# Masking the neighbour attention by a bf16 identity matmul into PSUM instead of in VectorE's maximum pass

### Which function is being tuned?

```python
B, N, C = x.shape                              # 64, 249, 64
adj = _knn_adjacency(x, 32)                    # True at each row's 32 nearest other tokens
q, k, v = jnp.split(x @ Wqkv, 3, axis=-1)      # 8 heads of 64
dots = jnp.einsum('bhnd,bhmd->bhnm', q, k) * SCALE
dots = jnp.where(adj[:, None, :, :], dots, -jnp.inf)
attn = jax.nn.softmax(dots, axis=-1)
out = jnp.einsum('bhnm,bhmd->bhnd', attn, v)
return out.transpose(0, 2, 1, 3).reshape(B, N, 512) @ Wout + bout
```

### Which lines change?

The mask is kept in bf16, and TensorE itself puts it into PSUM: ahead of the scores of a step it multiplies an identity in bf16 by the mask (498 columns, once for each of the two heads), which starts the accumulation, and the scores are added to it (`start=False`). VectorE's fused pass (add mask, minimum of the negated sum, write `Z`) becomes one plain negated maximum over both tiles of a head, straight from PSUM, with nothing written but the maxima. ScalarE's exponential reads PSUM in place of `Z`. So the banks of `pS` are held until the exponentials are done (before: until the maxima), and TensorE waits for the mask ahead of the first scores of a pair.

```diff
+        ident16 = st.sb("ident16", [128, 128], BF16)
-        mask = st.sb("mask", [PT, 2, 2, 2, T])
+        mask16 = st.sb("mask16", [PT, 2, 2, 2, T], BF16)
-        Z = st.sb("Z", [PT, 2, 2, 2, T])
@@ TensorE, scores
                     if s == 0:
+                        pe.wait_ge(*mask_ready.after(n))
                         pe.wait_ge(*qk_ready.after(n))
-                    pe.wait_ge(*max_ready.after(n, 2 * (s - 2) + 1))
+                    pe.wait_ge(*exp_ready.after(n, 2 * (s - 2) + 1))
                     st.held(pe)
+                    for c in range(2):
+                        pe.matmul(pS[:, 2 * (s % 2) + c, 0:2 * T], ident16[0:PT, 0:PT],
+                                  mask16[:, u, b, :, :].rearrange("p t n -> p (t n)"), start=True, stop=True)
                     for t in range(2):
                         for c in range(2):
                             r = slice(c * D, (c + 1) * D)
                             ins = pe.matmul(pS[:, 2 * (s % 2) + c, t * T:(t + 1) * T],
-                                            qT[r, u, hp, b, t * OFF:t * OFF + PT], kT[r, u, b, :], start=True,
-                                            stop=True, tile_position=(c * D, 0))
+                                            qT[r, u, hp, b, t * OFF:t * OFF + PT], kT[r, u, b, :], start=False,
+                                            stop=True, tile_position=(c * D, 0), skip_group_check=True)
@@ ScalarE, exps
-                        ins = a.activation(P[:, r, c, t, :], Z[:, r, c, t, :], ACT.Exp, scale=-1.0,
+                        ins = a.activation(P[:, r, c, t, :], pS[:, 2 * r + c, t * T:(t + 1) * T], ACT.Exp,
                                            bias=nb[:, r, c, t:t + 1], accum_out=den[:, r, c, t:t + 1])
@@ VectorE
+                v.tensor_copy(ident16[:, :], ident[:, :])
                         if since(n, 2):
-                            v.wait_ge(*max_ready.after(n - 2))
+                            v.wait_ge(*s_done.after(n - 2))
                         v.wait_ge(*rounds.after(n))
-                        v.tensor_scalar(mask[:, u, :, :, :], near[:, :, :, :], TAKEN, NEG, ALU.not_equal,
+                        v.tensor_scalar(mask16[:, u, :, :, :], near[:, :, :, :], TAKEN, NEG, ALU.not_equal,
                                         ALU.mult).then_inc(*mask_ready.one())
@@ VectorE, main
                         v.wait_ge(*exp_ready.after(n, 2 * (s - 2) + c))
-                        if s == 0:
-                            v.wait_ge(*mask_ready.after(n))
-                        st.held(v)
-                        for t in range(2):
-                            ins = v.tensor_tensor_reduce(Z[:, s % 2, c, t, :], pS[:, 2 * (s % 2) + c, t * T:(t + 1) * T],
-                                                         mask[:, u, s // HP, t, :], -1.0, -TAKEN, ALU.add, ALU.min,
-                                                         nb[:, s % 2, c, t:t + 1])
-                        ins.then_inc(*max_ready.one())
+                        v.tensor_reduce(nb[:, s % 2, c, :], pS[:, 2 * (s % 2) + c, 0:2 * T].rearrange(
+                            "p (t n) -> p t n", t=2), AX.X, ALU.max, negate=True).then_inc(*max_ready.one())
```

### What did one profiled run look like?

How to read it: one execution, slowest core, us unless ns; L and a number is a source line. 1 busy time by engine, 2 the same in 40 slices (tenths; PEclk the granted TensorE clock), 3 DMA queues, 4 the chain that set the end, 5 groups by cost and what they waited for, 6 DMA issues and landing times. The chain is left out here.

```text
span 4932.6 us, 113160 instructions
## 1 busy us (share of the span) xinstructions
PE 4218.3 (86%) x31953; PEld 2889.4 (59%) x31953; DVE 2855.4 (58%) x9480; ACT 2358.4 (48%) x5965; POOL 2093.1 (42%) x2436
## 2 busy tenths in 40 slices
PE   7599947676999996999966677799999999799999
PEld 6377723464666664666656544466666666466665
DVE  2477625454566663444434366688888888454554
ACT  5355524210233332444423233588888888555555
POOL 0133337553344441222247655355555555333333
PEclk9999966696799997999965567899999999899999
DMA  1111123221011103333311122000000000133332
GB/s 44 37 28 28 25 43 98 64 56 38 19 27 25 26 24 69 80 78 78 78 33 42 40 52 49 19 10 13 10 13 10 13 10 11 42 70 70 76 72 58
DMA packets 483133, 207.20 MB, mean 42 GB/s; under 512 B 452472, under 2 KB 473198, under 8 KB 482802
## 3 DMA queue, kind: packets, MB, share of 16 engines
q1 hardware_dynamic: 482930, 204.98, 18.4%
HBM read 158.99 MB, written 45.91 MB: 42 GB/s over the span
## 5 line engine op out<-in xcount | busy, mean ns | idle before, releaser
L3366 POOL TENSOR_TENSOR att_P<-att_P,att_rden 125x498 f32<-125x498 f32 x512 | 521.0, 1018 | 511.5 <-DVE att_rden L3654 510.8
L3549 ACT ACTIVATE att_P<-att_Z,att_nb 125x249 f32<-125x249 f32 x1024 | 502.0, 495 | 25.8 <-DVE att_nb L3666 24.1
L2654 DVE TENSOR_TENSOR moe_hT<-moe_silu,moe_pH 128x498 f32<-128x498 f32 x384 | 258.8, 674 | 327.1 <-ACT moe_silu L2640 327.1
L3989 ACT ACTIVATE sw_hT<-sw_pH,sw_b 128x498 f32<-128x498 f32 x512 | 318.3, 673 | 242.9 <-PE sw_pH L3943 242.9
L3472 PEld LDWEIGHTS att_pP<-att_ident,att_P 124*125 124x125 f32 (+1 forms) x2048 | 262.2, 187 | 233.0 <-issue 233.0
L3472 PE MATMUL att_pP<-att_ident,att_P 124*125 124x124 f32 (+1 forms) x2048 | 349.3, 293 | 49.5 <-issue 28.3
L3666 DVE CUSTOM_DVE_ANT_0 att_Z<-att_pS,att_mask 125x249 f32<-125x249 f32 x1024 | 365.7, 411 | 28.5 <-PE att_pS L3460 26.5
L2640 ACT ACTIVATE moe_silu<-moe_pH 128x498 f32<-128x498 f32 x384 | 225.3, 587 | 287.1 <-PE moe_pH L2597 201.3
L3556 ACT ACTIVATE att_PTr<-att_pP 125x498 f32<-125x498 f32 x512 | 297.0, 580 | 96.2 <-PE att_pP L3472 88.0
L3853 POOL TENSOR_TENSOR sw_acc<-sw_acc,sw_Z 128x249 f32<-128x249 f32 x224 | 155.3, 693 | 386.1 <-DVE sw_Z L4063 385.3
L2573 POOL TENSOR_TENSOR moe_xe<-moe_share,moe_x 128x1992 f32<-128x1992 f32 x32 | 130.1, 4065 | 445.4 <-DMA moe_share<-mixing 445.4
(11 more groups left out here) (465 smaller groups left out, 10575.5 us busy)
## 6 DMA issues: line engine op xcount, KB each, us to landing
moe_share<-mixing SPq DMA_DIRECT2D x64, 498.0 KB
sw_share<-mixing SPq DMA_DIRECT2D x64, 498.0 KB
ffn_W<-in_ffn_pairs SPq DMA_DIRECT2D x64, 192.0 KB
att_F<-h_stream SPq DMA_DIRECT2D x192, 62.5 KB
att_X<-h_stream SPq DMA_DIRECT2D x192, 62.5 KB
h_stream<-att_H SPq DMA_DIRECT2D x64, 62.5 KB
ffn_F<-h_stream SPq DMA_DIRECT2D x64, 62.5 KB
ret_F<-h_stream SPq DMA_DIRECT2D x64, 62.5 KB
```

The source lines that it names most:

```text
L2654: v.tensor_tensor(hT[:, u, k, :, :], sl[:, k % 3, :, :], pH[:, k % 3, :, T:2 * T], ALU.mult).then_inc(*hid_ready.one())
L3366: g.tensor_tensor(own, own, bc(rden[:, j % 2, c, :], T), ALU.mult).then_inc(*scaled.one())
L3549: ins = a.activation(P[:, r, c, t, :], Z[:, r, c, t, :], ACT.Exp, scale=-1.0, bias=nb[:, r, c, t:t + 1], accum_out=den[:, r, c, t:t + 1])
L3989: a.activation(hT[:, k % 4, :, :], pH[:, place, :, 0:T], ACT.Relu, bias=b1[:, k:k + 1]).then_inc(*hid_ready.one())
```

### How long did it take before?

| | before |
|---|---|
| median of 3 runs | 4932.11 us (4924.05 to 4934.52) |
| profiled execution | 4934.52 us, span 4932.6 us |
| PE busy (span) | 4218.3 us, 86% |
| DVE busy | 2855.4 us, 58% |
| ACT busy | 2358.4 us, 48% |
| POOL busy | 2093.1 us, 42% |
| maximum pass L3666, DVE, x1024 | 365.7 us, mean 411 ns |
| scores L3460, PE, x2048 | 284.4 us, mean 396 ns |
| exponentials L3549, ACT, x1024 | 502.0 us, mean 495 ns |

### What happened to the run time?

Slower: a run takes 1.0% more time than it did.

| | before | after |
|---|---|---|
| median of 4 runs | 4928.08 us (4909.56 to 4934.52) | 4979.31 us (4972.28 to 4985.36) |
| profiled execution, span | 4934.52, 4932.6 us | 4976.66, 4974.9 us |
| the stage, start of the first to the start of the last distances added (31 pairs apart) | 1082.2 us | 1130.3 us |
| PE busy in 3140 to 4200 us | 1013.98 us | 1057.86 us |

The change made the program 1.05% slower (ratio 1.0105, 95% interval 1.0083 to 1.0128), 51 us by the medians. The growth is in the stage: it is 48 us longer from the first to the last row of `att_near`. In the profiled executions the stages ahead of it ended 10 us earlier after the change (first row of `att_near` at 3101.1 against 3111.3 us). The change touches nothing there, so I take it for scatter; it is the main reason why the spans differ by 42 us only.

The account below looks back on a forecast made before the run. The prediction took TensorE to bound the last attention stage: 120 us for the matmuls, minus 13 hidden in gaps, plus 0 to 5 for the mask, about +108 us. It expected 5,040 us, between 5,000 and 5,072.

Parts of the forecast that it names:

- TensorE sets the pace: Last attention stage: TensorE sets the pace, busy 1,014 of 1,060 us at a granted clock of 1.00.
- The price of the two matmuls: TensorE, ahead of the scores: two matmuls add 0.43 to 0.51 us a step over 256 steps, 109 to 131 us.
- What TensorE's gaps would hide: Last attention stage: of 46 us of TensorE gaps, waits for an earlier step's softmax, longer steps hide 10 to 15.
- Nothing for the lighter VectorE and ScalarE: Last attention stage: neither engine ends the stage's time, so VectorE's removed work and ScalarE's PSUM reads count for nothing.
- The strongest way to the other side: VectorE's chain (maximum, reciprocal) holds TensorE's pace; its shortening offsets the matmuls or more: about 4,915 us; chance of faster 0.06.
- The wait for the mask: Last attention stage: scores also wait for the mask, once per pair, adding 0 to 10 us over 32 pairs.

### Why the direction was right and the size wrong

**The main cause.** The change is slower because it takes work from VectorE and ScalarE, which had slack, and puts two bf16 matmuls a step on TensorE, which sets the pace of the stage. It costs only 51 us because TensorE had waits to give. On a full TensorE the two matmuls cost 97.5 us of the stage (measured by issuing them a second time). Added alone to the kernel before, they cost 59.5: 38.0 us went into waits that TensorE had anyway. The change as a whole lengthened the stage by 48.1: 11.4 us came back from the lighter engines. 97.5 - 38.0 - 11.4 = 48.1 us, and the program got 51 us slower (4928.08 to 4979.31; 1.05%, 0.83 to 1.28).

The forecast was some 108 us, made up of 120 for the matmuls, 13 taken off for gaps that hide them, and 0 to 5 for the wait for the mask. It missed the 48 of the stage by 60: 25 lie in the gaps, 22 in the price, 11 in the lighter engines and the rest in the mask.

**TensorE sets the pace: right.** It was busy for 1,014 of 1,060 us before and 1,058 after, at a granted clock of 1.00 both times. Every matmul added made the program longer: one by 33 us, two by 65, and the change with its two doubled by 143.

**The price of the two matmuls, forecast at 109 to 131 us: somewhat too high.** The forecast read 0.16 and 0.25 us between starts in an earlier stage, scaled them from 374 to 498 columns, and took 0.43 to 0.51 us a step. From the first mask matmul to the scores it is indeed 0.51 us. But the mask matmul starts 0.54 us behind the transposes, where the scores had started after 0.63: a step holds 0.42 us more, and the doubled pair of matmuls gave 0.41 us a step, 104 us over 256 steps (97.5 in the stretch by which the stage is measured here, which ends before the last scores). The Trainium skill's page "VectorE: DVE Perf Modes", section "The TRN2 errata", gives a matmul as 6 plus its columns in cycles of 2.4 GHz, by which one of 498 columns takes an estimated 210 ns; the traces agree, with 0.41 us for two.

**What TensorE's gaps would hide, forecast at 10 to 15 us: the step that failed most.** They hid 38. The forecast took about a quarter of the 46 us of gaps, with no reading for the quarter. The trace of before had one: nearly all of the 46 us lay ahead of one line, the transposes. More than half of it, 26.6 us, were 75 short waits, at most 0.6 us each, for which the profile names no releaser; in 500 us looked at closely, most of the late transposes start about 0.1 us after ScalarE has copied the previous ones out of their only PSUM bank. The scores and mask matmuls stand between two such blocks, so 0.42 us of added work runs in just that time; with the two matmuls alone added, these waits fell from 20.7 to 3.1 us in 500 us of the stage. One matmul took the idle time ahead of the transposes in the window from 46.4 to 26.1 us and made the stage 25 us longer, the second took it to 14.4 and cost 34, and later ones 49 each. That the matmuls were simply cheaper there is ruled out: added alone, they took the same 0.54 us from the transposes to the first matmul and 0.51 from there to the scores as in the change. The gaps in the record were also an undercount, which is how 38 us could be hidden where they fell by only 32: a projection was followed by transposes after a median of 0.62 us before and 0.52 after, and most of this tenth lies under the modelled end of the projection's record (0.59 us).

**Nothing for the lighter VectorE and ScalarE: wrong by 11 us.** Both have slack over the stage as a whole, but they ended some of TensorE's waits. What the change gave back by them is in the main not shorter arithmetic. Before, VectorE stood still for about 1.9 us at each turn of its loop over two pairs (some 1 us of it with its input ready), and reciprocal, scaling and transposes followed late. The instruction queue made 5 transfers a turn (35 in 500 us), one of which begins where the pause does. With the two matmuls alone added, 5.3 us of waits behind the late scaling were left in 500 us of the stage, and 3.1 behind ScalarE's copy; in the change it was 0 and 2.2. The fused passes took four VectorE instructions a head and the plain maximum takes one, so the loop shrank from 420 to 315 instructions (waits and register operations included; the traces hold 452 and 347 records a turn, as each of 32 `match_replace` leaves two), and transfers and pause are gone. That the number of instructions brings them back was tested, though not beside the mask matmuls: in the change without these, 54 memsets of one element a pair, laid in idle time, brought the loop to 423 instructions, and with it the transfers, the pause and 11 us of the stage (the program took 4916.0 us where before took 4932.18, and 4904.72 against 4930.93 without the memsets). The Trainium skill's page "Runtime: NRT & Kernel Launch", section "Instruction fetch mechanics", says that a taken branch to a target outside the two loaded pages of 256 instructions has to wait until the target's page is fetched. The traces agree in that a transfer begins with the pause; but two such pages hold 512 instructions, an estimate by that page's figure and more than 423, so by this rule it would also matter where the loop lies in them. No run here varied that by itself. The rest of the 27 us that the lighter engines gave with the mask matmuls left out is less sure. With the exponentials put back on SBUF (495 ns each in place of 474 from PSUM) the stage took 8 us longer; what is then left, some 8 us, would be VectorE's shorter pass, if the parts add up. Most of both is lost behind the matmuls, which eat the same waits.

**The strongest way to the other side, a VectorE chain that holds TensorE, at 4,915 us:** the lighter engines do shorten the stage. With the mask matmuls left out the kernel took 4904.72 us against 4930.93 (ratio 0.9949, 0.9932 to 0.9965). But that is 26 us, and the matmuls cost more; and by the traces the largest part of it is the pause at the loop's turn, not the length of the maximum.

**The wait for the mask, forecast at 0 to 10 us over the stage, with 0 to 5 in the sum: right.** After the change TensorE waited for the mask once, for 1.1 us, ahead of the scores of the last pair. It shows no wait for an exponential ahead of the scores, so the longer hold of the PSUM banks cost nothing either.

What stays open: the 38 and the 11 us depend on the order in which they are counted (the lighter engines give 27 us if taken first, and the matmuls then cost 75). The 8 us of ScalarE and the 8 us of the shorter pass are differences of single traces; by the program's medians ScalarE's part would be 17 (9 us under before in place of 26). At what number of instructions between 315 and 420 the pause sets in, whether it hangs on the number or on where the loop lies, and why there are 5 transfers a turn, was not tried.

### What carries over to other kernels?

Price work that moves to the pace-setting engine in two steps: its length by starts, from the block before to the block behind, and then the waits of that engine just behind it, looked up by the line that waits and by what had ended 0.1 us earlier; short waits of the size of the added work were mostly swallowed here. An engine with slack can still be worth relieving, by its instruction count as well as by its time: look for a pause that recurs with the loop, and for transfers of the instruction queue beside it. The two effects draw on the same waits and don't add up: here the lighter engines alone were worth 27 us of the stage, and together with the added matmuls only 11.

### What did the runs show of the hardware?

A bf16 matmul of 498 columns costs 0.20 us in a full queue at a clock of 1.00, though its record is 373 ns long. A loop of VectorE with 420 instructions paused for some 1.9 us at every turn, one with 315 did not, and with 54 memsets a pair added to that one, 423 in all, it paused again. 18 memsets of one element, of 59 ns each by their records, went through VectorE in 0.28 us. A plain maximum over 498 columns in PSUM takes VectorE 668 ns and the next starts about 0.59 us after it, where two fused passes of 249 columns with a written sum took 0.34 us each from start to start: leaving out the sum and its write saved only about a seventh.
